# Third-round places of a graph network: one-hot products on a table in SBUF in place of 12 indirect gathers

**Trace summary.** The page is one execution under the profiler, slowest core; times in us unless marked ns, Lnnn a source line. Parts: engine busy times, 40 slices in busy tenths (PEclk is TensorE's granted clock), DMA queues, the critical chain, the costliest instruction groups (busy, mean ns, idle before and its releaser), DMA issues.

```text
span 1656.8 us, 12192 instructions
## 1 busy us (share of the span) xinstructions
PE 595.6 (36%) x2523; PEld 318.2 (19%) x2523; DVE 1126.5 (68%) x3242; ACT 180.7 (11%) x374; POOL 1215.7 (73%) x1193
## 2 busy tenths in 40 slices
PE   0106774126666453373500225500000004655550
PEld 0002221012222243121300113200000003434440
DVE  7779998349999999898838874761312069788600
ACT  0000000000000131000102322500000002222210
POOL 5777776777777777777767577787777744777775
PEclk9999887555555555555555567755555555555555
DMA  1314772511111111120122022020000031000000
GB/s 39 88 44 162 249 249 69 185 20 20 19 20 19 14 14 14 21 85 1 13 87 88 10 91 90 9 102 12 24 13 14 12 106 29 23 23 23 11 13 9
DMA packets 53800, 88.38 MB, mean 53 GB/s; under 512 B 25216, under 2 KB 44712, under 8 KB 49753
## 3 DMA queue, kind: packets, MB, share of 16 engines
q0 software_dynamic: 37712, 19.20, 7.8%
q1 hardware_dynamic: 9550, 42.33, 6.7%
q10 hardware_dynamic: 6458, 26.03, 4.3%
HBM read 43.22 MB, written 45.23 MB: 53 GB/s over the span
## 4 chain that ended last, share of the span: by engine, by line
POOL 45%; DVE 28%; issue 18%; PE 4%; DMA 2%; POOLq 1%; ACT 1%; DVEq 0%; SPq 0%
POOL buf_ab L973 12%; POOL x_src L973 9%; POOL rows L973 7%; POOL out_x L979 6%; POOL h_table L979 5%; DVE x_ring L1624 5%; DVE wide_c L1629 5%; POOL key_b L973 3%; DVE buf_ab L1690 2%; POOL level_table L979 2%; DVE buf_ab L1683 2%; DVE x_src L2009 2%; PE ps_o L2482 1%; PE ps_o L2480 1%; POOL key_i L973 1%
## 5 line engine op out<-in xcount | busy, mean ns | idle before, releaser
L979 POOL DMA_INDIRECT out_x<-rows,tail_index x196 | 199.5, 1018 | 98.3 <-issue 59.0
L973 POOL DMA_INDIRECT buf_ab<-in_x,dst_raw x196 | 199.4, 1018 | 69.6 <-issue 69.6
L973 POOL DMA_INDIRECT rows<-edge_rows,row_index x196 | 200.1, 1021 | 64.7 <-issue 59.4
L973 POOL DMA_INDIRECT x_src<-in_x,src_index x196 | 202.3, 1032 | 59.7 <-issue 59.7
L2412 PE MATMUL ps_u<-bond_rows,w_t 32*128 32x512 f32 x392 | 150.5, 1132 | 107.4 <-DVE x_ring L1624 98.9
L1624 DVE TENSOR_TENSOR x_ring<-ps_u,rows 128x1024 f32<-128x1024 f32 x98 | 115.3, 1218 | 5.7 <-PE ps_u L2412 2.0
L973 POOL DMA_INDIRECT x_src<-x_table,key_i x90 | 94.1, 1046 | 33.0 <-issue 27.1
L979 POOL DMA_INDIRECT h_table<-x_src,hot x90 | 89.6, 995 | 36.4 <-issue 27.1
L1629 DVE TENSOR_REDUCE wide_c<-x_ring 128x64 f32<-128x1024 f32 x98 | 114.3, 1207 | 0.0
L2503 PE MATMUL ps_o<-hot 128*128 128x391 f16 x392 | 100.4, 387 | 33.3 <-DVE hot L1339 31.6
L1337 DVE TENSOR_SCALAR hot<-lo_iota,src_lo 128x782 f16<-128x782 f16 x196 | 87.5, 446 | 3.3 <-PE ps_t L2498 1.4
(11 more groups left out here) (482 smaller groups left out, 1712.4 us busy)
## 6 DMA issues: line engine op xcount, KB each, us to landing
x_ring<-in_x ACTq DMA_DIRECT2D x6, 1136.0 KB, 5.6
out_x<-x_ring ACTq DMA_DIRECT2D x6, 1136.0 KB, 4.6
y_table<-x_ring SPq DMA_DIRECT2D x8, 784.0 KB, 8.6
buf_ab<-h_table SPq DMA_DIRECT2D x4, 1568.0 KB, 8.4
buf_ab<-in_x ACTq DMA_DIRECT2D x5, 1136.0 KB, 5.4
out_x<-buf_ab ACTq DMA_DIRECT2D x5, 1136.0 KB, 4.2
edge_rows<-buf_ab SPq DMA_DIRECT2D x7, 700.0 KB, 3.4
buf_ab<-in_x,dst_raw POOLq DMA_INDIRECT x196, 3.4
```

Source lines behind the costliest of these rows:

```text
L973: gp.indirect_dma_start(out=to, out_offset=None, in_=table, in_offset=bass.IndirectOffsetOnAxis(ap=rows_at, axis=0), bounds_check=table.sh ...
L979: gp.indirect_dma_start(out=table, in_=of, in_offset=None, out_offset=bass.IndirectOffsetOnAxis(ap=rows_at, axis=0), bounds_check=table.sh ...
```

**Old kernel.**

- median of 3 runs: 1667.33 us (1658.71 to 1667.34)
- the profiled execution's own time: 1658.55 us
- its span: 1656.8 us
- POOL (GpSimd) busy: 1215.7 us, 73%
- DVE (VectorE) busy: 1126.5 us, 68%
- PE (TensorE) busy: 595.6 us, 36%
- ACT (ScalarE) busy: 180.7 us, 11%
- the chain that ended last: POOL 45%, DVE 28%, issue 18%, PE 4%, DMA 2%
- granted TensorE clock, mean: 0.594 of full speed

**Computes.**

```
h = relu(layernorm(x)); x = x + L0(h, edge_attr_16)   # a 32x32 matrix per edge from its 16 attributes, summed by src
h = relu(layernorm(x)); x = x + L1(h)                 # two linear + batch-norm + relu steps per edge, summed
h = relu(layernorm(x)); x = x + L2(h, edge_weight)    # see below
h = relu(layernorm(x)); x = x + L3(h)                 # softmax-weighted sum by node, then a small MLP

# L2: three rounds of message passing
X = emb
for _ in range(3):
    msgs = w * X[col]
    X = segment_sum(msgs, row, num_segments=n)
```

**Patch.**

`level2_ranks` and its store and gathers are gone. `rank_level2` writes rank + 1 (0 for an edge without a place) and splits it into two f16 halves in `level2_map`, which takes the first 45 columns of `rank_map`, already read by then. `second_groups` splits the 12 addresses of each partition into partition and place, looks them up in three groups of four, and writes `level3_at`; the product banks and the buffer of the parts are ones that other stages use. TensorE and ScalarE get the same look-up in their order of work.

```diff
+        level2_map = rank_map[:, :, 0:NARROW]
...
+        ps_level2_turn = [ps_u[0][:, n, :].bitcast(F16) for n in range(2)]
+        ps_level2 = [[ps_u[1][:, n, NARROW * j:NARROW * (j + 1)] for j in range(4)] for n in range(2)]
+        level2_part = [x_ring[0][:, n * 4 * NARROW:(n + 1) * 4 * NARROW].rearrange("p (t w) -> p t w", w=NARROW) for n in range(2)]
...
# SyncE, narrow()
-                sp.wait_ge(level2_ranked, 1)
-                sp.dma_start(level2_ranks.rearrange("(p t) k -> p (t k)", p=P), rank_words[:, 0:NARROW])\
-                    .then_inc(level2_ranks_stored, 16)
...
# ScalarE, narrow(), after the loads of level2_in
+                copy_hot(MAPS + len(RANK_GROUPS), LEVEL2_GROUPS, ps_level2_turn)
                 norm_halves(NARROW_NORM)
...
# GpSimd, narrow()
                 gp.wait_ge(level2_back, 16 * 4)
-                gp.wait_ge(level2_ranks_stored, 16)
-                for j in range(LEVEL2):
-                    gather(level3_at[:, j:j + 1], level2_ranks, level2_in[:, 1 + j, RANK_AT:RANK_AT + 1], got_level3)
                 at_second(second_x, x2_table, LAST_AT, got_second_x)
                 gp.wait_ge(sums_stored, 16 * 4)
                 at_second(second_s1, first_sums, RANK_AT, got_first_sums)
                 at_second(second_e, rest_sums, RANK_AT, got_rest_sums)
-                gp.wait_ge(got_level3, 16 * LEVEL2)
+                gp.wait_ge(level3_known, 1)
                 gp.wait_ge(h_made, 4)
                 gp.wait_ge(sums_stored, 16 * 6)
                 at_third(second_sums, got_second_sums)
...
# VectorE
+            def parts_and_places(part, place, of, width):
+
+                ROUND = 12582912.0
+                link(v.tensor_scalar(part, of, 1.0 / width, 0.5 / width - 0.5, ALU.mult, ALU.add))
+                link(v.tensor_scalar(part, part, ROUND, None, ALU.add))
+                link(v.tensor_scalar(part, part, ROUND, None, ALU.subtract))
+                link(v.scalar_tensor_tensor(place, part, -float(width), of, ALU.mult, ALU.add))
...
# rank_level2()
-                    step(v.tensor_scalar(whole2, whole2, 0.0, float(NOWHERE), ALU.is_equal, ALU.mult))
-                    step(v.tensor_scalar(upto2, upto2, level2_from, -1.0, ALU.add, ALU.add))
-                    settle()
-                    link(v.tensor_tensor(rank_words[:, 0:NARROW], upto2, whole2, ALU.add))
-                    v.sem_inc(level2_ranked, 1)
+                    link(v.tensor_scalar(whole2, whole2, 0.0, None, ALU.is_gt))
+                    link(v.scalar_tensor_tensor(rank_words[:, 0:NARROW], upto2, level2_from, whole2, ALU.add, ALU.mult))
+                    bits_of = dst_index[:, NARROW:2 * NARROW]
+                    for half, bits in enumerate((127, 0x7fff80)):
+                        link(v.tensor_scalar(bits_of, rank_words[:, 0:NARROW], bits, None, ALU.bitwise_and))
+                        link(v.tensor_copy(level2_map[:, half, :], bits_of))
...
# second_groups()
                     v.sem_inc(second_listed, 1)
+                    part, place, found = (k[:, 0:LEVEL2] for k in (rank_at_part, rank_at_place, rank_found))
+                    link(v.tensor_copy(found, level2_in[:, 1:1 + LEVEL2, RANK_AT]))
+                    parts_and_places(part, place, found, NARROW)
+                    look_up(MAPS + len(RANK_GROUPS), LEVEL2_GROUPS, part, place, ps_level2, level2_part, found)
+                    link(v.tensor_scalar(place, found, 0.0, float(NOWHERE + 1), ALU.is_equal, ALU.mult))
+                    link(v.scalar_tensor_tensor(level3_at, found, -1.0, place, ALU.add, ALU.add))
+                    v.sem_inc(level3_known, 1)
                     link(v.tensor_copy(wide_row[:, :], second_from[:, LEVEL2 - 1:LEVEL2].to_broadcast([P, D])))
...
-                step(v.memset(level3_at, NOWHERE))
...
# TensorE, narrow()
                 group_carry(live_s, NARROW - 1)
+                look_up(MAPS + len(RANK_GROUPS), LEVEL2_GROUPS, ps_level2_turn, ps_level2, level2_map)
                 turn_wide(wide_row[:, :])
                 group_carry(live_s, NARROW - 1)
```

More of the change, by code:

```diff
@@ L64, in gnn @@
     WORDS = -(-LOS // 16)
+    LEVEL2 = 12
     MAP = 7
@@ L69, in gnn @@
     MAP_GROUPS = [range(MAP * g, MAP * g + MAP) for g in range(MAPS)]
+    LEVEL2_GROUPS = [range(j, min(j + 4, LEVEL2)) for j in range(0, LEVEL2, 4)]
     RANK_GROUPS = [range(j, min(j + 4, NARROW)) for j in range(0, NARROW, 4)]
@@ L84, in gnn @@
     GROUPS = -(-QUADS // 4)
-    LEVEL2 = 12
     LISTED2 = 24
@@ L113, in gnn @@
         level2_table = dram("level2_table", (P * LEVEL2 + 2, 6), I32)
-        level2_ranks = dram("level2_ranks", (P * NARROW, 1), I32)
         live_table = dram("live_table", (SLOTS + 2, 4), I32)
@@ L455, in gnn @@
         level2_back = sem("level2_back")
-        level2_ranked = sem("level2_ranked")
-        level2_ranks_stored = sem("level2_ranks_stored")
-        got_level3 = sem("got_level3")
+        level3_known = sem("level3_known")
         got_second_x = sem("got_second_x")
@@ L1824, in count_level2 @@
                 link(v.tensor_copy(live_at, live_at_f))
[L1825 to L1830, removed]
+                parts_and_places(rank_at_part[:, :], rank_at_place[:, :], live_at_f, TILES)
                 look_up(MAPS, RANK_GROUPS, rank_at_part, rank_at_place, ps_ranks, rank_part, rank_found)
```

**Forecast.** GpSimd's queue of indirect transfers was taken as the limit: 14.5 us saved up to the store of the first sums, less 0.5 us for disturbance; from 1667.3 us it expected 1652.5 us, range 1642 to 1658.

**After the run.** Faster: a run takes 0.97% less time than it did.

The kernel became faster, and about as foreseen: 1644.41 us median (1643.41 to 1653.7, 12 runs) against 1665.63 us (1657.92 to 1668.58, 12 runs). The ratio is 0.9903, with a 95% interval of 0.9885 to 0.9922, so 1% off, or 13 to 19 us.

The account below looks back on a forecast made before the run.

Parts of the forecast that it names:

- GpSimd is the limit here, and 20.0 us of gathers stand on the path: GpSimd's queue of indirect transfers: 12 gathers of third-round places, 1158.47 to 1178.49, leave the path, one stretched to 4.54 us.
- The saving is cut short by the store of the first sums, ready near 1179.6; 14.5 us remain: GpSimd's first gather of first sums: waits for their store until 1179.6 instead of starting at 1194.1, 14.5 us less.
- The look-up takes 10 to 12 us, ends near 1116 and delays nothing: New VectorE, TensorE and ScalarE work in VectorE's 23.79 us idle stretch before 1129.79; its reader comes after 1200.
- 0.5 us for GpSimd and VectorE disturbing each other: During the look-up: 0.5 us taken off the saving for the two engines disturbing each other.
- The strongest way to the other side: Look-up before second half's norm waits for ScalarE and TensorE, first sums pass 1194 us: kernel 1672 us; slower 0.03.
- 1652.5 us from 1667.3: Whole kernel: expected time after the change from the time before; faster by over 0.5% had chance 0.89.

**Why the prediction was right.**

The main cause: GpSimd's queue of indirect transfers was the path to the end, and the change took 12 transfers of 1.30 us each (1.00 us and 0.30 us of issue) out of it, 15.6 us. The table of first sums, which VectorE makes and which is then stored in memory, had been there almost 15 us before GpSimd read it (its store was issued at 1177.1 and took 2.2 us; the gather started at 1194.09). That table now became the limit and kept 1.6 us of the 15.6. The queue had come to this point 0.35 us earlier besides, so the first gather that needs these sums started at 1179.75 us instead of 1194.09, 14.3 us earlier, and the span fell by 14.5 us, from 1656.8 to 1642.3. With the 12 gathers put back beside the new look-up, the gain was gone: 1659.28 us, ratio to the kernel before 0.9984 (0.9957 to 1.0011), and 36.89 us from the last gather of x2 rows at the 45 columns to the first gather of first sums, against 36.92 before the change and 22.85 after it.

- **GpSimd is the limit here, and 20.0 us of gathers stand on the path.** Right, and so was the reservation that the whole 20.0 us would not be saved: of the 20.0 us between 1158.47 and 1178.49, only 15.6 belong to the gathers themselves. The rest was one gather stretched to 4.54 us (3.5 us over its normal time) and smaller stretches. They belong to the moment and not to what is gathered: after the change a gather of x2 rows in the same place took 4.53 us. Whoever had summed the removed instructions' time would have promised 20.0 us, 4.4 us more than their room and 5.7 us more than the 14.3 gained.
- **The saving is cut short by the store of the first sums, ready near 1179.6; 14.5 us remain.** Right: the gather started at 1179.75, after 1.91 us of idleness with the DMA of the first sums as its releaser. That this store is a floor, and no coincidence, was shown by leaving out the 12 gathers of x2 rows as well: GpSimd then idled for 21.80 us, the distance stayed at 22.79 us, and the time did not fall below that of the changed kernel. That 1179.6 came within 0.2 us of it was partly luck. VectorE's last instruction was to end at 1176.98 and the store to take 2.2 us, which makes 1179.2, and nothing is named for the rest; measured, it ended at 1176.63, and 3.1 us passed until the gather started (0.1 to the store, 2.3 in it, 0.8 behind it).
- **The look-up takes 10 to 12 us, ends near 1116 and delays nothing.** Right in effect, too large in size: it took 7.8 us and ended at 1112.92. The estimate took the rate of the older look-up with rows of 196 numbers (36.7 us for 45 columns, which is 9.8 us for 12 and not the 9 it said). With rows of 45 the four selecting instructions take 0.78 us instead of 1.40, and the sum over them 0.34 us instead of 0.97. The error cost nothing, since 23.8 us were free and 15.4 of them still are. With the look-up left out and the gathers not put back, the distance was 22.86 us, the same as with it.
- **0.5 us for GpSimd and VectorE disturbing each other.** Not needed: during the look-up the gathers of x2 rows kept their 0.99 to 1.00 us at a spacing of 1.30 us. They were 0.48 us ahead of the kernel before when it began and 0.49 us when it ended.
- **The strongest way to the other side: the look-up waits long for ScalarE and TensorE and pushes the first sums back.** It waited 0.43 us, once, and the last instruction of the first sums started 0.35 us earlier than before, not later.
- **1652.5 us from 1667.3.** The difference of 14.8 us was close to the 14.5 us between the spans, though its terms do not give it: 14.5 less 0.5 is 14.0, which from 1667.3 makes 1653.3. The level was partly luck. The median of three from which I counted lay in the upper of two groups of times 7 to 9 us apart, and the twelve runs after the change have their median in the lower one, 1644.41 us. The range held it because the lowest time before (1658.71 us) had been allowed to pull its lower end down to 1642; without that the right mechanism would have come with a wrong range.

**What to carry to other kernels.**

When instructions leave a queue that sets the end, do not sum their time: find the next instruction of that queue that waits for somebody else, and subtract from the room gained what that partner will now be late by. Time that an instruction is held while another engine works need not leave with the instruction; here its neighbour inherited it (4.54 us before, 4.53 after). And new work of 8 us on three engines is free if it lies in an idle stretch that ends on a transfer and its reader comes almost 100 us later (1112.92 and 1211.18 here): look for the idle time before the next instruction of that engine first, then for the cost.

**What the runs showed of the hardware.**

The two groups of times have one place in the traces where most of the difference arises. In all five traces (the kernel before, the changed one and the three of the experiments) VectorE runs 32 scans in a row, some 14.8 us, with both inputs in SBUF, while GpSimd gathers from `node_last`. The kernel after the change, in the lower group, timeline of GpSimd under the scan, which runs from 766.42 to 781.26:

```profile
773.67 1.08 POOL L973 DMA_INDIRECT key_b<-node_last,hot  x1 [0.30 <-issue]
775.06 1.07 POOL L973 DMA_INDIRECT key_b<-node_last,hot  x1 [0.31 <-issue]
```

The kernel with neither look-up nor gathers of places, in the upper group, VectorE and then GpSimd:

```profile
766.29 14.86 DVE L1554 TENSOR_TENSOR_SCAN wide_c<-goes_on,wide_c 128x196 f32<-128x196 f32 x32
...
772.19 1.06 POOL L972 DMA_INDIRECT key_b<-node_last,hot  x1 [0.30 <-issue]
773.55 8.46 POOL L972 DMA_INDIRECT key_b<-node_last,hot  x1 [0.30 <-issue]
782.32 1.00 POOL L972 DMA_INDIRECT key_b<-node_last,hot  x1 [0.31 <-issue]
```

One gather takes 8.46 us and ends at 782.01, 0.9 us after the scan's end at 781.15; the ones before it took 1.06 to 1.15 us under the same scan. The same stretch of one gather, 8.45 to 8.46 us, stands in all three traces of the upper group and in neither of the lower group (longest gather there 1.25 and 1.29 us). Its excess is 7.4 us, and at the last of the 45 gathers of x2 rows these traces are still 6.8 to 7.2 us late, against 7.1 to 9.1 us between the medians of a kernel's two groups. No trace of the kernel before or of the changed one in its upper group was kept, so for those two the cause is concluded and not seen. The stretched gather of 4.5 us on the path of the change has the same shape: it starts 1.1 us after a scan of 4.8 us with both inputs in SBUF began (1166.22) and ends at 1171.89, 0.9 us after the scan's end at 1171.02. A single long instruction of VectorE can hold a gather in the same way, as the kernel before shows (VectorE, then GpSimd):

```profile
832.46 5.22 DVE L1885 TENSOR_TENSOR buf_ab<-x_src,wide_c 128x4864 f32<-128x4864 f32 x1 [0.42 <-DVE carry_t L1575]
...
832.53 6.02 POOL L973 DMA_INDIRECT x_src<-in_x,src_index  x1 [0.30 <-issue]
```

The gather ended at 838.55, 0.9 us after the instruction's end at 837.68. A scan whose first input lies in PSUM left the transfers alone. In the kernel before one ran from 874.05 to 888.76, and the gathers that started under it took 0.99 to 1.00 us; another ran from 1066.61 to 1081.32, and the scatters under it took 0.98 us.

```profile
874.05 14.71 DVE L1599 TENSOR_TENSOR_SCAN buf_ab<-ps_t,buf_ab 128x196 f32<-128x196 f32 x32
...
880.37 1.00 POOL L973 DMA_INDIRECT x_src<-x_table,key_i  x1 [0.30 <-issue]
```

What makes one gather among some ten under the same scans stay behind, and why in one execution and not in the next, no run here tells.

The Trainium skill, in SBUF — State Buffer, section "Who interferes with whom", says that a VectorE instruction with two SBUF inputs contends with a GpSimd instruction that reads SBUF, and that one with at most one SBUF input, outside VectorE's 2-port modes, does not. The traces agree with the second half (gathers of 0.99 to 1.00 us and scatters of 0.98 us under scans fed from PSUM), and with the first in part: most gathers ran on beside the scan at 1.06 to 1.09 us, while single ones were held until it was over. The section writes "fully blocks" of the loser beside an instruction in a 2-port mode; beside these scans that word would fit the single gathers alone.
